# Gate and bias weights with their halves side by side, ranks and logits further on, four banks for the slots, and a last low half in three parts

### What is the reference?

```python
x = x + tanh(g_xattn) * cross_attention(ctx, layernorm(x))     # softmax over the 2048 tokens, per context row
# a = softmax(ctx @ y.T, axis=-1); result = a.T @ ctx          # ctx 1601 x 256, y 2048 x 256
xt = layernorm(x)
logits = xt @ gate_w + gate_b                                  # 8 experts
idx = argmax(logits)
sel = (xt @ expert_w[idx]) + expert_b[idx]                     # 256 -> 512
x = x + tanh(g_ffn) * (sel @ out_w + out_b)                    # 512 -> 256
```

### What does the change do?

There are seven parts.

1. The high and low halves of the gate weights lie side by side in one tile of 16 columns, and so do those of the expert bias (16 columns as stationary operand). A tile's logits are four products instead of six, the bias eight instead of twelve. The two partial sums come out side by side; VectorE adds them with one more addition for the logits, and the bias has four rows instead of two, which a product with ones sums up.
2. `ob` has 16 rows, of which GpSimd clears all before eight are loaded.
3. In a step, ranks and logits come after seven context tiles instead of four, and the order in the first steps changes.
4. The slots' results go round four banks instead of two.
5. The low half of the last context tile is made by VectorE in three parts: columns up to 256, up to 512, and the rest, and the third comes after the first residual. The waits of ScalarE and TensorE for it move accordingly.
6. At the start VectorE makes the low halves of groups 4 and 5 ahead of the first chunk's maximum.
7. TensorE takes the second chunk's high products by halves, as it does the first's, and waits for low halves later.

```diff
+        eb_hl = sb("eb_hl", [P, KH, 2 * NE], F16)
+        ob = sb("ob", [2 * NE, O], F32)
+        gw_hl = sb("gw_hl", [P, KD, 2 * NE], F16)
...
-        O_BANKS = (5, 1)
-        logits_ps = ps[:, G_BANK, 0:NE]
+        O_BANKS = (5, 1, 2, 3)
+        logits_ps = [ps[:, G_BANK, h * NE:(h + 1) * NE] for h in range(2)]
...
+            nc.gpsimd.memset(ob[:, :], 0.0).then_inc(ob_zeroed, 1)
...
             act.wait_ge(ctxn_ready, NS)
-            act.wait_ge(p_lo_ready, NS + 1)
-            act.wait_ge(p_lo_pool_ready, NF)
...
             y2T_out(0, 0)
+            act.wait_ge(p_lo_ready, NS + 2)
+            act.wait_ge(p_lo_pool_ready, NF)
             weight_high(0, 0, 0, 1)
...
+            group_low(4)
+            group_low(5)
             chunk_max(0)
-            for n in range(4, NG):
-                group_low(n)
+            group_low(6)
+            group_low(7)
             chunk_max(1)
...
             prob_low(NF, REST, 0, slice(0, 2 * P))
             gated(NF, REST)
             context_low(NF, REST)
-            prob_low(NF, REST, 0, slice(2 * P, T))
+            prob_low(NF, REST, 0, slice(2 * P, 4 * P))
...
-                nc.vector.tensor_tensor(lg[:, :], logits_ps, gb[:, :], ALU.add).then_inc(lg_done, 1)
+                nc.vector.tensor_tensor(lg_part[:, :], logits_ps[1], gb[:, :], ALU.add).then_inc(lg_half, 1)
                 if last:
                     place_add(i - 1)
+                dve.wait_ge(lg_half, i + 1)
+                nc.vector.tensor_tensor(lg[:, :], logits_ps[0], lg_part[:, :], ALU.add).then_inc(lg_done, 1)
...
             residual(0, 0)
+            prob_low(NF, REST, 0, slice(4 * P, T))
             residual_scale(0, 0)
...
-            def first_half(h):
+            def first_half(c, h):
-                pe.wait_ge(tr_hi_done, h + 1)
+                pe.wait_ge(tr_hi_done, 2 * c + h + 1)
...
-            first_high(0, 1)
+            first_half(1, 0)
+            first_half(1, 1)
...
             first_low(0, 1)
-            pe.wait_ge(tr_lo_done, 6)
+            first_low(0, 2)
             first_high(0, 3)
-            first_low(0, 2)
...
-                    for part, other in ((eb_hi, ow_hi), (eb_hi, ow_lo), (eb_lo, ow_hi)):
-                        ins = nc.tensor.matmul(ps[0:NE, BIAS_BANK, 0:O], part[:, c, :], other[:, c, :],
-                                               start=m == 0, stop=m == 3 * KH - 1)
+                    for other in (ow_hi, ow_lo):
+                        ins = nc.tensor.matmul(ps[0:2 * NE, BIAS_BANK, 0:O], eb_hl[:, c, :], other[:, c, :],
+                                               start=m == 0, stop=m == 2 * KH - 1)
...
-                for k in range(KD):
-                    for part, other in ((0, gw_hi), (0, gw_lo), (1, gw_hi)):
-                        ins = nc.tensor.matmul(logits_ps, y2T[:, b, part, k, :], other[:, k, :], start=m == 0, stop=m == 3 * KD - 1)
-                        m += 1
+                for part, w in ((0, 2 * NE), (1, NE)):
+                    for k in range(KD):
+                        ins = nc.tensor.matmul(ps[:, G_BANK, 0:w], y2T[:, b, part, k, :], gw_hl[:, k, 0:w],
+                                               start=part == 0 and k == 0, stop=part == 1 and k == KD - 1)
...
             def step(s, u):
-                attend(s, u, range(4))
+                attend(s, u, range(7))
                 ranks(s - 3)
                 logits(s - 2, u)
-                attend(s, u, range(4, 11))
+                attend(s, u, range(7, 11))
                 y2_transposes(s - 1, 1 - u)
...
-            attend(3, 1, range(9))
+            attend(3, 1, range(11))
             logits(1, 1)
-            attend(3, 1, range(9, 11))
-            ranks(0)
             y2_transposes(2, 0)
             attend(3, 1, range(11, NS))
-            attend(4, 0, range(6))
+            pe.wait_ge(p_lo_ready, NS + 2)
+            attend(4, 0, range(4))
+            ranks(0)
+            attend(4, 0, range(4, 8))
+            logits(2, 0)
+            attend(4, 0, range(8, 11))
             ranks(1)
-            logits(2, 0)
-            attend(4, 0, range(6, 11))
...
             def slot_bias(n):
-                if n >= 2:
-                    pe.wait_ge(o_done, n - 1)
+                if n >= 4:
+                    pe.wait_ge(o_done, n - 3)
```

More of the change, by code:

```diff
@@ L138, in bass_flamingo_gated_block @@
         y2T = late[:, 4 * D:8 * D].bitcast(F16).rearrange("p (b s k t) -> p b s k t", b=4, s=2, k=KD)
-        bias_f = late[0:NE, 8 * D:9 * D]
-        bias_hl = late[0:NE, 9 * D:10 * D].bitcast(F16).rearrange("e (s o) -> e s o", s=2)
+        bias_f = late[0:2 * NE, 8 * D:9 * D]
+        bias_hl = late[0:2 * NE, 9 * D:10 * D].bitcast(F16).rearrange("e (s o) -> e s o", s=2)
         rest = 10 * D
@@ L151, in bass_flamingo_gated_block @@
         eb = sb("eb", [P, KH, NE], F32)
-        eb_hi = sb("eb_hi", [P, KH, NE], F16)
-        eb_lo = sb("eb_lo", [P, KH, NE], F16)
-        ob = sb("ob", [NE, O], F32)
+        eb_hl = sb("eb_hl", [P, KH, 2 * NE], F16)
+        ob = sb("ob", [2 * NE, O], F32)
         gw = sb("gw", [P, KD, NE], F32)
-        gw_hi = sb("gw_hi", [P, KD, NE], F16)
-        gw_lo = sb("gw_lo", [P, KD, NE], F16)
+        gw_hl = sb("gw_hl", [P, KD, 2 * NE], F16)
+        lg_part = sb("lg_part", [P, NE], F32)
         gb = sb("gb", [P, NE], F32)
@@ L221, in bass_flamingo_gated_block @@
         C_BANKS, FOLD_BANKS, T_BANKS, G_BANK, R_BANK, BIAS_BANK = (7, 5), (2, 3, 4, 7), (6, 0), 1, 0, 4
-        O_BANKS = (5, 1)
-        logits_ps = ps[:, G_BANK, 0:NE]
+        O_BANKS = (5, 1, 2, 3)
+        logits_ps = [ps[:, G_BANK, h * NE:(h + 1) * NE] for h in range(2)]
         rank_ps = ps[:, R_BANK, 0:NE]
-        count_ps = ps[:, G_BANK, NE:2 * NE]
+        count_ps = ps[:, G_BANK, 2 * NE:3 * NE]
         sorted_rows = nc.dram_tensor("sorted_rows", [NP * REGION + P, ROW], F32, kind="Internal").ap()
@@ L250, in bass_flamingo_gated_block @@
         rz_done, rz_ready, ctxn_hi_done, ctxn_ready = sems("rz_done rz_ready ctxn_hi_done ctxn_ready")
-        bias_acc, bias_step, rest_ready = sems("bias_acc bias_step rest_ready")
+        bias_acc, bias_step, ob_zeroed, rest_ready = sems("bias_acc bias_step ob_zeroed rest_ready")
         wT_scaled, wT_hi_done, wT_lo_done, fold_ready, fold_hi_done, fold_lo_done = sems(
@@ L256, in bass_flamingo_gated_block @@
         y2_ready, y2T_ready, y2T_hi_done, y2T_lo_done = sems("y2_ready y2T_ready y2T_hi_done y2T_lo_done")
-        logits_ready, lg_done, lmax_done, wsel_done, wmax_done, onehot_ready, signed_ready, seen_ready = sems(
-            "logits_ready lg_done lmax_done wsel_done wmax_done onehot_ready signed_ready seen_ready")
+        logits_ready, lg_half, lg_done, lmax_done, wsel_done, wmax_done, onehot_ready, signed_ready, seen_ready = sems(
+            "logits_ready lg_half lg_done lmax_done wsel_done wmax_done onehot_ready signed_ready seen_ready")
         rank_ready, place_added, place_masked, place_ready = sems("rank_ready place_added place_masked place_ready")
@@ L305, in _ @@
             sp.dma_start(ctx[0:REST, NF, :], ctx_rest).then_inc(ctx_loaded, 16)
-            sp.dma_start(ob[:, :], out_b.rearrange("(a o) -> a o", a=1).broadcast_to([NE, O])).then_inc(bias_loaded, 16)
+            sp.wait_ge(ob_zeroed, 1)
+            sp.dma_start(ob[0:NE, :], out_b.rearrange("(a o) -> a o", a=1).broadcast_to([NE, O])).then_inc(bias_loaded, 16)
             sp.wait_ge(empty_ready, 2)
@@ L334, in _ @@
             sp.wait_ge(c_ready, NT)
[L335 to L340, removed]
+            for n in range(4):
+                part, h = n // 2, n % 2
+                sp.dma_start(bias2[n:n + 1, :].rearrange("a (e o) -> a e o", e=NE),
+                             bias_hl[part * NE:(part + 1) * NE, h, :]).then_inc(bias_spread, 16)
+            nothing = empty[4:P, 0:D].bitcast(F16)
+            sp.dma_start(bias2[4:P, :].rearrange("p (n c) -> p n c", c=2 * D),
+                         nothing.unsqueeze(1).broadcast_to([P - 4, NE * O // (2 * D), 2 * D])).then_inc(bias_spread, 16)
             sp.wait_ge(slot_row_ready, 2)
@@ L450, in _ @@
             pool.wait_ge(small_loaded, 80)
-            split_weight(KH, eb[:, :, :], eb_hi[:, :, :], eb_lo[:, :, :])
-            split_weight(KH + 1, gw[:, :, :], gw_hi[:, :, :], gw_lo[:, :, :])
+            split_weight(KH, eb[:, :, :], eb_hl[:, :, 0:NE], eb_hl[:, :, NE:2 * NE])
+            split_weight(KH + 1, gw[:, :, :], gw_hl[:, :, 0:NE], gw_hl[:, :, NE:2 * NE])
             nc.gpsimd.tensor_scalar(gb[:, :], gb[:, :], W_SCALE, None, ALU.mult).then_inc(w_ready, 1)
@@ L788, in folded_bias @@
                 dve.wait_ge(bias_loaded, 16)
-                nc.vector.scalar_tensor_tensor(out=bias_f, in0=ps[0:NE, BIAS_BANK, 0:O], scalar=C_UNSCALE, in1=ob[:, :],
+                nc.vector.scalar_tensor_tensor(out=bias_f, in0=ps[0:2 * NE, BIAS_BANK, 0:O], scalar=C_UNSCALE, in1=ob[:, :],
```

(29 more changed lines are left out.)

### What did one profiled run look like?

The page is one execution under the profiler, slowest core; times in us unless marked ns, Lnnn a source line. Parts: engine busy times, 40 slices in busy tenths (PEclk is TensorE's granted clock), DMA queues, the critical chain, the costliest instruction groups (busy, mean ns, idle before and its releaser), DMA issues.

```text
span 214.0 us, 4966 instructions
## 1 busy us (share of the span) xinstructions
PE 197.3 (92%) x1518; PEld 140.9 (66%) x1518; DVE 165.1 (77%) x526; ACT 118.0 (55%) x186; POOL 141.5 (66%) x176
## 2 busy tenths in 40 slices
PE   0987999999999999989999999999999999999870
PEld 0844444444444445868889898999999889766640
DVE  1898599999999999776977776757667884877750
ACT  2369488888888888746235243333445335645310
POOL 2569969679877344904969788888788710277663
PEclk9999999999999999999999999999999999999996
DMA  5989999999100600010124132140413114477321
GB/s 158 371 264 348 303 252 266 281 267 260 60 0 0 196 0 0 3 62 0 28 75 126 47 128 83 69 123 26 122 50 121 56 53 124 109 218 198 110 77 39
DMA packets 24700, 27.11 MB, mean 127 GB/s; under 512 B 2644, under 2 KB 23080, under 8 KB 24682
## 3 DMA queue, kind: packets, MB, share of 16 engines
q1 hardware_dynamic: 22730, 22.40, 38.2%
q0 software_dynamic: 1680, 4.22, 5.4%
q10 hardware_dynamic: 272, 0.26, 0.4%
HBM read 12.65 MB, written 13.76 MB: 123 GB/s over the span
## 4 chain that ended last, share of the span: by engine, by line
PE 65%; DVE 22%; ACT 4%; issue 3%; DMA 2%; POOLq 1%; POOL 0%; SPq 0%; DVEq 0%; ACTq 0%
PE ps L1172 20%; PE ps L1059 19%; PE ps L1148 10%; PE ps L1311 6%; DVE p_lo L755 4%; DVE smax L735 4%; DVE stat L654 2%; DMA xr<-in_x_dram 2%; PE ps L1285 2%; PE ps L1074 2%; PE ps L1091 2%; PE ps L1182 2%; PE ps L1298 2%; DVE yT_lo L665 1%; ACT prob L537 1%
## 5 line engine op out<-in xcount | busy, mean ns | idle before, releaser
L1172 PE MATMUL ps<-cT_hi,p_hi 128*128 128x256 f16 x208 | 56.0, 272 | 0.8 <-DVE xr L845 0.8
L1172 PE MATMUL ps<-cT_hi,p_lo 128*128 128x256 f16 x194 | 52.8, 272 | 0.0
L1172 PE MATMUL ps<-cT_lo,p_hi 128*128 128x256 f16 x194 | 52.8, 272 | 0.0
L394 POOL TENSOR_TENSOR p_lo<-prob,p_hi 128x1024 f16<-128x1024 f32 (+1 forms) x12 | 25.5, 2127 | 17.2 <-ACT p_hi L542 17.2
L469 POOL TENSOR_SCALAR stage<-stage 128x512 f32<-128x512 f32 x16 | 23.9, 1493 | 17.6 <-ACT prob L570 10.0
L537 ACT ACTIVATE prob<-ps,nbias 128x2048 f32<-128x2048 f32 (+1 forms) x13 | 25.6, 1968 | 12.4 <-DVE nbias L738 8.7
L490 POOL DMA_INDIRECT out_dram<-p_lo x19 | 18.9, 993 | 20.0 <-DVE p_lo L978 17.1
L735 DVE TENSOR_REDUCE smax<-ps 128x1 f32<-128x2048 f32 (+1 forms) x12 | 27.5, 2289 | 2.4 <-PE ps L1091 2.1
L755 DVE TENSOR_TENSOR p_lo<-prob,p_hi 128x1024 f16<-128x1024 f32 (+2 forms) x14 | 28.4, 2029 | 1.1 <-ACT p_hi L542 1.1
L542 ACT ACTIVATE p_hi<-prob 128x2048 f16<-128x2048 f32 (+1 forms) x13 | 24.8, 1910 | 0.4
L1059 PE MATMUL ps<-yT_hi,cT_hi 128*128 128x512 f16 (+1 forms) x88 | 22.6, 379 | 0.1
(11 more groups left out here) (183 smaller groups left out, 456.7 us busy)
## 6 DMA issues: line engine op xcount, KB each, us to landing
sorted_rows<-empty SPq DMA_DIRECT2D x4, 2201.5 KB, 23.5
stage<-in_L_ffn_expert_w_t_dram SPq DMA_DIRECT2D x8, 512.0 KB, 4.1
p_lo<-sorted_rows SPq DMA_DIRECT2D x19, 129.5 KB, 2.3
xr<-in_x_dram SPq DMA_DIRECT2D x3, 512.0 KB, 6.4
ctx<-in_ctx_dram SPq DMA_DIRECT2D x1, 1536.0 KB
stage<-in_ctx_t_dram SPq DMA_DIRECT2D x1, 768.0 KB, 8.6
stage<-in_ctx_t_dram SPq DMA_DIRECT2D x1, 577.0 KB, 9.5
xr<-in_x_dram SPq DMA_DIRECT2D x2, 256.0 KB, 4.1
```

The source lines that it names most:

```text
L394: nc.gpsimd.tensor_tensor(p_lo[:, bass.ds(j, 1), POOL_T:T].rearrange("p a t -> p (a t)"), prob[:, b, POOL_T:T], p_hi[:, bass.ds(j, 1), POO ...
L1172: ins = nc.tensor.matmul(ps[:, C_BANKS[b], 0:D], left[0:right.shape[0], j, bass.ds(i * P, P)], right, start=j == 0 and m == 0, stop=j == N ...
```

### What were the times without the change?

| | |
|---|---|
| median of 3 runs | 216.74 us (216.37 to 216.76) |
| the profiled execution | 216.08 us, its span 214.0 us |
| TensorE (PE) busy | 197.3 us, 92% |
| VectorE (DVE) busy | 165.1 us, 77% |
| GpSimd (POOL) busy | 141.5 us, 66% |
| ScalarE (ACT) busy | 118.0 us, 55% |
| `attend` products, line 1172 | 20% of the chain that ended last |
| `score_products`, line 1059 | 19% of that chain |
| scatters to the output, line 490 | 19, mean 993 ns |

### What was expected?

TensorE was taken to bound most of the span, GpSimd's scatters the very end. Start -0.5, end of the softmax 0, loop -0.7 and slots -0.9 summed to -2.1 us: 214.6 us, range 213.4 to 216.3.

### What happened to the run time?

About level: a run takes 0.34% more time than it did.

| | before | after |
|---|---|---|
| median | 216.75 us (216.15 to 217.09, 16 runs) | 217.25 us (216.71 to 218.24, 16 runs) |
| ratio | | 1.0034, interval 1.0019 to 1.0049 |
| the profiled execution, its span | 216.08 us, 214.0 us | 216.71 us, 215.0 us |
| PE, DVE busy | 197.3, 165.1 us | 195.3, 167.7 us |

The kernel is slower by 0.5 us going by the medians, and by 0.7 us going by the ratio. TensorE has 2.0 us less to do and takes longer.

A forecast was written before the change was run, and what follows sets the result against it.

The forecast's parts named there:

- the loop: Sixteen tiles' logits on a full TensorE: four products take about 0.10 us against 0.15 for six, VectorE's addition fits slack; -0.7 us.
- The start: Two groups' low halves go ahead of a VectorE maximum, so scores begin about 0.5 us earlier and the softmax loop shifts; -0.5 us.
- The end of the softmax: Two thirds of a 2.01 us low half move behind the first residual, still before its scale; TensorE trades waits: 0.
- The shorter bias product: At the end of the softmax, it ends at the same wait for the normalised context: 0.
- The slots: The final scatters take 24.33 us for 18 steps, 23.0 at GpSimd's rate; four banks let TensorE run ahead: -0.9 us.
- The sentence on the other side: Low half before scale, later logits and ranks delay norm and routing some 1.5 us each: about 217.6 us; slower's chance 0.07.

### Why was the prediction wrong?

The prediction was 214.6 us, a sum of -2.1 us; measured were 217.25 us, +0.5.

**The step that failed** is the loop. It was counted as -0.7 us for fewer logits products, with VectorE's additional work said to fit into its slack. The products were priced rightly: four take 0.10 us instead of 0.15, and the nine steps from the seventh to the sixteenth tile became 0.37 us shorter (41.18 against 41.55 us). But the move of the first tile's ranks (the products that give each token its place among those of its expert) was given no price. The sum counts what TensorE has to do there, and not when VectorE, whose order is fixed, asks for the ranks. VectorE's slack did not take the additional work whole either: ahead of the seventh tile it costs about 0.2 us.

**The main cause of the slower time** is that move. The first ranks now follow four context tiles of the fifth token tile, and VectorE stands 2.00 us for them between two additions. TensorE then stands 1.20 us for the third tile's logits and 1.08 us for the fourth tile's transposes, and the stretch from the first tile's transposes up to these takes 13.75 instead of 11.82 us (+1.93). With these ranks alone put back behind the second tile's logits, that stretch took 12.08 us, and the changed kernel took 215.93 us and was 0.26% faster than before (0.9974, interval 0.9955 to 0.9992) instead of 0.34% slower. With only the new order of the first two tiles' ranks and the third tile's logits, the kernel before took 13.47 us for the stretch and 218.21 us in all, 1.8 us more than the 216.43 beside it. With the last low half undivided again, the kernel took 218.23 us and the two waits stayed at 1.20 and 1.08 us, so that part is not the cause.

**A second wait** was not foreseen either: 1.23 us ahead of the seventh tile's transposes (0.15 before), +1.06 us up to it. About 0.7 us of it is one addition of 8 columns on VectorE that was held 1.01 us until a GpSimd subtraction ended. With the ranks put back and that subtraction moved behind a scatter, the addition took 0.16 us, the wait 0.51, and the stretch from the fourth to the seventh tile 14.30 us instead of 15.15. The 0.2 us by which that is still longer than the 14.09 of before match, in the rows, the second addition of the logits. The median did not show the gain (215.85 us, 0.9969, against 0.9974): in that kernel's profiled execution the slots took 0.55 us longer and waited more for their rows. What this wait costs in time is therefore open.

**The start** (-0.5 us predicted, from a 0.51 us wait for a low half): right, in mechanism and nearly in size. The wait is gone. The second chunk's products by halves changed the start too, and the two were not tried apart. Counted from the start of the first score chunk, the loop's first score product comes 14.85 to 15.03 us later in four traces with the new start, and 15.60 to 15.76 us later in two with the old, so the gain is about 0.7 us. Counted from the start of the execution the two traces differ by 0.63 us, but there executions of the same code lie up to 0.7 us apart.

**The end of the softmax** (0 predicted: the first residual earlier, but its scale still behind most of the low half): right. From the first score to the first tile's transposes it is 70.34 us before and 70.35 after; TensorE's 0.8 us wait for the residual became 0.68 us for the norm. The prediction spoke of two thirds of the low half behind the residual; it is six sevenths, 1536 of 1792 columns and 1.72 us. The shorter bias product changed nothing in that sum either.

**The slots** (-0.9 us predicted, bounded by GpSimd's rate): right. The 18 steps of the scatters take 23.34 instead of 24.33 us, 1.30 us each, and TensorE's waits for a bank are gone: GpSimd sets the pace. The prediction's own rows, 23.0 us at GpSimd's rate, would have allowed 1.3 us and not only 0.9.

The sentence on the other side, at 217.6 us, named three things together: the low half ahead of the first scale, later logits and ranks that hold up norm and routing, and a VectorE that cannot follow the freed banks. Only the later ranks proved true. That its number lies close to the measured 217.25 us is luck in part.

### What carries over to other kernels?

When an instruction is moved on one engine, look up where its result stands in the other engines' fixed order: everything behind that place moves with it, work for other tiles too. Here 2.00 us of idle time on VectorE, which is busy 78% of the span, cost TensorE, which bounds the kernel, 1.7 us within the next two tiles. And a shift of a few tenths of a microsecond decides whether a small operation of VectorE meets a GpSimd subtraction; in these traces such a meeting shows as a row several times longer than its kind, which ends together with the subtraction.

### What was not expected of the hardware?

- A VectorE operation on 8 columns with two inputs in SBUF took 1.01 us instead of 0.16 when a GpSimd subtraction of 1.16 us had begun 0.16 us before it, and both ended within 0.01 us. Where VectorE began 0.02 us first (kernel before), it took 0.16 us; ahead of a GpSimd multiplication the same lead did not help (0.65 us, with the ranks put back).
- In one profiled execution, with the low half undivided, TensorE's granted clock was 0.51, the level of 1.2 GHz, for 3.3 us after a stretch in which TensorE had been busy 1.66 of 3.90 us; in the changed kernel's profile it stayed at 1.00 behind a stretch in which TensorE had been busy just as long, 1.66 of 3.90 us.
